# Depthwise convolution as full-array matmuls with block-diagonal taps, with its jobs reordered

## Chip, core and metric

The kernel runs on one core of one Trainium2 chip. The metric is the device time of one execution in microseconds (us), as the median over several executions. Engines are named as in the profile: PE is TensorE (PEld its weight loads), DVE is VectorE, ACT is ScalarE, POOL is GpSimd, SP is SyncE.

## The reference, cut to what matters

```python
# x: (8, 32, 32, 64), float32
x = x + L0(group_norm(x))
x = x + L1(group_norm(x))

def L0(s):                                   # advection-diffusion block
    g  = relu(bn(dwconv3x3(s, wg)))          # two depthwise 3x3 convolutions
    g1 = relu(bn(dwconv3x3(s, wg1)))
    gy, gx = sobel(s)                        # reflect padding
    Dx, Dy = 1 / (gy*gy/4 + 1), 1 / (gx*gx/4 + 1)
    # coefficients D, c0, cm_x, cp_x, cm_y, cp_y, E from g, g1, Dx, Dy
    for _ in range(5):
        h_new = D * (c0*h0 - 2*E*h + cm_x*roll(h, 1, W) + cp_x*roll(h, -1, W)
                     + cm_y*roll(h, 1, C) + cp_y*roll(h, -1, C)) + D * 0.4 * s
        h0, h = h, h_new
    return relu(bn(h))

def L1(s):                                   # dense 3x3 conv, ternary weights
    w_q = alpha(W) * ternary(W)              # alpha: mean of the kept |W|
    return relu(conv3x3(s, w_q) + b)
```

## The kernel before, in words

The batch of 8 images is two tiles t = 0, 1 of four images. A tile is [128 partitions = 32 rows x 4 images, 2048 = 32 columns x 64 channels]. Each engine runs a program written out by hand, strictly in order, and waits on semaphores. The work falls into a setup (group norm, Sobel, both depthwise convolutions, coefficients; to about 135 us for both tiles, part of it beside the first steps), ten steps of five products each (`ORDER` = (k, t) pairs; DVE multiplies into a ring of three buffers, PE adds the products up by transposing them into PSUM), and a tail (second group norm, dense convolution, output).

**PSUM slots.** PSUM is cut into four slots of 1024 columns. Every piece of PE work that is read by another engine is a job of `job_table()`: a name and a slot, listed in the order in which PE does them. Before a job, PE waits until all earlier jobs of its slot were read (`take`, semaphore `slot_free`); a reader frees a slot with the instruction that reads it (`frees`) or, where several instructions read, with a small memset after them (`leave`). Since PE is in order, a job whose slot is not free holds up all jobs behind it.

**Jobs of the setup, per tile t.** `gy_t_h`, `gx_t_h`: Sobel halves, computed by PE from `hi_s` and `lo_s` (a split of the normalised input that only one tile at a time can use; PE matmuls at L985), squared by ACT (`sobel_square`) into `coef[t, 0]` and `coef[t, 1]`. `t2_t_h`: the input transposed with (4 channels x 32 columns) on the partitions, copied by ACT to `sT` (`to_depthwise`). `cv_t_q`, four quarters: the depthwise convolutions, copied with ReLU by ACT into g and g1 (`to_natural`, two instructions a quarter). `wsum` and `alpha`: tiny matmuls that sum over partitions for the ternary weights; DVE's `ternary()` waits for `wsum`, and DVE computes 1/n from `alpha`.

**Depthwise before.** A channel's 3x3 filter is a banded 32x32 matrix along the columns for each dy. Channels are cut into 4 row groups a of 16 channels cg. For each cg and dy, four matmuls run, one per a, each on its own 32 partitions: stationary `sT` 32x128, moving 32x64 (two convolutions x 32 output columns), each a into its own PSUM bank. They are float32, and every one shows as two MATMUL records in the profile (96 instructions give 192 records). One call `depthwise(t, h)` does 8 of the 16 channels cg and fills the two slots of two quarters at once, after four bias matmuls (L1002, `ones_r` times `shift_rows`). ACT first multiplies the taps, in place, by the batch norm's scale (`scale_taps`, one instruction per cg and convolution, 128x96).

**The memory that is shared.** `taps_m` lies in tile 1's `coef[1, 3:5]` until the coefficients of tile 1 are made. `first_two[0]` and `first_two[1]` lie over `hi_s` and `lo_s`: DVE's `first_source(0)` and ACT's `to_natural(1, q)` write there and wait for PE's last Sobel job, `gx_1_1`.

**DVE's setup program.** `denominator(0)` (waits for the squares), `ternary()`, `split_lo(1)` (writes `lo_s` of tile 1), `newton(0)` (waits for `reciprocal_first(0)` on ACT), `diffusivities(0)` (signals `sb_ready`), the alpha arithmetic, `divergence(0)` (waits until all four quarters `cv_0_q` were read, and for ACT's `d_of(0)`), `over_channels`, `scaled_g`, `source(0)`, `plus_columns`, `minus_columns`, `first_source(0)`, `denominator(1)` (waits for ACT's squares of tile 1 and its shifted copy into `coef[1, 2]`), step (0, 0), `newton(1)`, `diffusivities(1)`, step (1, 0), and so on.

Of the kernel before, what the change touches and what calls it, by code (L numbers as in the profile page):

```python
# [14 lines left out]
B, H, W, C = 8, 32, 32, 64  # L15
# [27 lines left out]
def job_table():  # L43
# [35 lines left out]
def network(nc, x, wide_taps, norms, matrices, out_cols, conv_w, out):  # L79
# [11 lines left out]
    with ExitStack() as ctx:  # L91
# [45 lines left out]
        taps_m = coef[:, 1, 3:5, :].rearrange("p a n -> p (a n)")[:, 0:CG * 6 * W]\  # L137
# [177 lines left out]
        def _(act):  # L315
# [63 lines left out]
            def to_natural(t, q):  # L379

                name = f"cv_{t}_{q}"
                wait_job(act, name)
                if t:
                    wait_job(act, "gx_1_1")
                src = slot_ap(name).rearrange("p (a g v w) -> p v w a g", a=2, v=2, w=W)
                rows, groups = slice(2 * (q % 2), 2 * (q % 2) + 2), slice(8 * (q // 2), 8 * (q // 2) + 8)
                for v, g in enumerate((gN, g1N)):
                    dst = g[t].rearrange("p (w a g) -> p w a g", a=CP, g=CG)[:, :, rows, groups]
                    ins = copy(dst, src[:, v], ACT.Relu)
                frees(ins, name)  # L390
# [65 lines left out]
            for b, k, m, dx in ((0, 0, 0, 0), (0, 1, 0, 1), (0, 1, 1, 0), (1, 0, 0, 2), (1, 0, 1, 1), (1, 1, 1, 2)):  # L456
                copy(dense_m[64 * k:64 * k + 64, b, :, 64 * m:64 * m + 64], tern[64 * k:64 * k + 64, :, dx, :])\
                    .then_inc(dense_m_ready, 1)
            act.wait_ge(dense_m_ready, 6)
            for q in range(4):  # L460
                to_natural(1, q)
# [91 lines left out]
        def _(dve):  # L553
# [338 lines left out]
            source(0)  # L892
            columns_made = plus_columns(0)
# [46 lines left out]
        def _(pe):  # L940
# [50 lines left out]
            def depthwise(t, h):  # L991

                pe.wait_ge(taps_ready, 16 * (h + 1))
                pe.wait_ge(shift_ready, 2)
                pe.wait_ge(ones_r_ready, 1)
                pe.wait_ge(s_pads, 2 * TILES)
                wait_reader(pe, f"t2_{t}_{h}")
                banks = [take(f"cv_{t}_{2 * h + a // 2}")[:, (a % 2) * BANK:(a % 2 + 1) * BANK] for a in range(CP)]
                shifts = shift_rows[:, :].rearrange("p (g v a) -> p g v a", v=2, a=CP)
                for a in range(CP):  # L1000
                    columns = shifts[:, 8 * h:8 * h + 8, :, a].unsqueeze(3).broadcast_to([128, 8, 2, W])
                    mm(banks[a], ones_r[:, :], columns, start=True, stop=False, skip_group_check=True)  # L1002
                for j in range(8):
                    for dy in range(3):
                        for a in range(CP):
                            p = slice(W * a, W * a + W)
                            ins = mm(banks[a][:, j * 2 * W:(j + 1) * 2 * W], sT[t][p, 8 * h + j, dy * BT:dy * BT + 128],  # L1007
                                     taps_m[p, 8 * h + j, dy, :, :].rearrange("p v n -> p (v n)"),
                                     start=False, stop=(dy == 2), skip_group_check=True)
                            if (j, dy) == (7, 2) and a % 2:  # L1010
                                ins.then_inc(pe_job, 1)
# [142 lines left out]
            depthwise(0, 1)  # L1154
            pe.wait_ge(kept_ready, 1)
            small("alpha", 2, ones[:, :], wred[:, 3:5])
            for g in range(2):
                for h in range(2):
                    sobel(1, g, h)
# [3 lines left out]
            depthwise(1, 1)  # L1163
            last = None
# [44 lines left out]
def banded(np, taps):  # L1209

    wide = np.zeros((CG, CP, W, 3, 2, W), taps[0].dtype)
    for v, wg in enumerate(taps):
        for dx in range(3):
            for w_out in range(W):
                w_in = w_out + dx - 1
                if 0 <= w_in < W:
                    for a in range(CP):
                        wide[:, a, w_in, :, v, w_out] = wg[:, dx, a * CG:(a + 1) * CG].T
    return np.ascontiguousarray(wide.reshape(4, 4, 128, 3 * 2 * W).transpose(0, 2, 1, 3)).reshape(4, 128, -1)
# [48 lines left out]
```

## Time and profile before

| | us |
|---|---|
| median of 3 runs (lowest, highest) | 324.27 (321.98, 327.07) |
| the profiled execution | 327.07 |
| its span, first to last instruction | 324.1 |
| DVE busy | 270.0 |
| PE busy | 254.3 |
| ACT busy | 129.1 |

The profiled execution is the slowest of the three runs; 3 us of it lie outside the span. Times below are us from the span's start. A row of the timeline reads: start, duration (of the whole merged row), engine, source line, operation, what is written and read with shapes, how many instructions are merged, and in brackets how long the engine sat idle before the row and what released it. L325 is the helper through which ACT issues every activation, so ACT's rows are told apart by their tiles and shapes.

### The profile page before, as it was taken

The numbers are of one execution on the slowest core, as the hardware profiler recorded it, in microseconds if no ns is written. First come the engines' busy times: TensorE is split into PE (matmuls) and PEld (weight loads), VectorE is DVE, ScalarE is ACT, GpSimd is POOL, SyncE is SP. The second block draws the span as 40 slices with busy tenths as digits, with TensorE's granted clock in tenths as the row PEclk, the third lists the DMA queues.
The fourth block names the chain that finished last, engine by engine and source line by source line (L and its number), as shares of the span: only waits on it lengthen the run. The fifth ranks groups of instructions, "written<-read, shape, count | busy, mean of one in ns | idle before, by whom it ended". The sixth has DMA issues, their size and how long they took to land.

```text
span 324.1 us, 5181 instructions
## 1 busy us (share of the span) xinstructions
PE 254.3 (78%) x2252; PEld 228.0 (70%) x2252; DVE 270.0 (83%) x224; ACT 129.1 (40%) x198; POOL 7.2 (2%) x25
## 2 busy tenths in 40 slices
PE   0125779999887999997008999999999987788794
PEld 0114569797776996686008999998998977776683
DVE  1896343499899999579999999999999999997921
ACT  3235569905671252512002244152351150451943
POOL 1000000000000000001000001011010000000000
PEclk9999986557995589999656999999999999799999
DMA  7540000000000000000600003361951003000033
GB/s 255 167 157 0 0 0 5 1 2 2 0 2 2 2 2 0 0 2 0 129 0 2 0 2 65 67 129 18 231 111 35 1 0 131 0 2 0 0 129 129
DMA packets 5173, 14.44 MB, mean 45 GB/s; under 512 B 2336, under 2 KB 2336, under 8 KB 4128
## 3 DMA queue, kind: packets, MB, share of 16 engines
q0 software_dynamic: 720, 5.24, 8.0%
q1 hardware_dynamic: 4144, 8.16, 7.7%
q10 hardware_dynamic: 288, 0.72, 0.7%
q8 instruction: 17, 0.28, 0.3%
q14 instruction: 4, 0.03, 0.0%
HBM read 6.79 MB, written 2.10 MB: 27 GB/s over the span
## 4 chain that ended last, share of the span: by engine, by line
DVE 34%; PE 12%; issue 3%; ACT 1%; DVEq 0%; ACTq 0%
DVE ring L796 21%; PE psum L1048 5%; PE psum L1121 4%; DVE first_two L872 3%; DVE stats L809 2%; PE psum L956 2%; DVE coef L839 2%; DVE coef L804 1%; DVE coef L755 1%; DVE coef L771 1%; DVE first_two L576 1%; DVE coef L850 1%; ACT coef L325 0%; DVE lo L845 0%; DVE mv L812 0%
## 5 line engine op out<-in xcount | busy, mean ns | idle before, releaser
L796 DVE TENSOR_TENSOR ring<-coef,state 128x2048 f32<-128x2048 f32 x51 | 113.5, 2290 | 6.2 <-ACT state L325 5.1
L1048 PE MATMUL psum<-mats,ring 128*128 128x128 f32 x816 | 96.0, 277 | 7.0 <-DVE ring L796 6.9
L1048 PEld LDWEIGHTS psum<-mats,ring 128*128 128x128 f32 x816 | 90.9, 143 | 10.6 <-DVE ring L796 10.2
L325 ACT ACTIVATE state<-psum 128x1024 f32<-128x1024 f32 x36 | 35.1, 1024 | 94.2 <-PE psum L1048 60.0
L1007 PEld LDWEIGHTS psum<-coef,state 32*128 32x128 f32 x768 | 36.1, 289 | 2.0 <-issue 2.0
L1007 PE MATMUL psum<-coef,state 32*128 32x64 f32 x768 | 36.8, 378 | 0.0
L1048 PE MATMUL psum<-mats,first_two 128*128 128x128 f32 x144 | 20.7, 306 | 18.6 <-DVE first_two L576 18.6
L576 DVE SCALAR_TENSOR_TENSOR coef<-coef 128x2048 f32<-128x2048 f32 x15 | 34.4, 2291 | 0.4
L1048 PEld LDWEIGHTS psum<-mats,first_two 128*128 128x128 f32 x144 | 19.0, 161 | 18.9 <-issue 18.8
L325 ACT ACTIVATE coef<-psum 128x512 f32<-128x512 f32 (+1 forms) x22 | 17.2, 792 | 33.6 <-PE psum L1007 21.4
L985 PE MATMUL psum<-hi_s,sobel_m 128*128 128x512 f32 (+2 forms) x48 | 21.1, 443 | 7.0 <-DVE lo_s L638 5.8
L1121 PE MATMUL psum<-hi,dense_m 128*128 128x512 f32 x48 | 19.4, 404 | 0.5 <-DVE lo L845 0.5
L985 PE MATMUL psum<-lo_s,sobel_m 128*128 128x512 f32 (+2 forms) x48 | 19.6, 430 | 0.0
L1121 PE MATMUL psum<-lo,dense_m 128*128 128x512 f32 x48 | 18.9, 393 | 0.0
L985 PEld LDWEIGHTS psum<-hi_s,sobel_m 128*128 128x128 f32 x48 | 11.4, 237 | 10.0 <-issue 8.1
L325 ACT ACTIVATE coef<-coef 128x2048 f32<-128x2048 f32 (+1 forms) x8 | 13.8, 1754 | 10.8 <-DVE coef L716 10.7
L956 PE MATMUL psum<-mats,state 128*128 128x128 f32 x128 | 16.4, 284 | 0.3 <-ACT state L325 0.3
L956 PEld LDWEIGHTS psum<-mats,state 128*128 128x128 f32 x128 | 15.3, 149 | 0.6 <-ACT state L325 0.5
L325 ACT ACTIVATE ring<-state 128x2048 f32<-128x2048 f32 x4 | 11.3, 2827 | 7.6 <-DVE state L618 5.8
L985 PEld LDWEIGHTS psum<-lo_s,sobel_m 128*128 128x128 f32 x48 | 11.2, 233 | 1.9
L850 DVE TENSOR_TENSOR coef<-coef 128x512 f32<-128x512 f32 (+1 forms) x6 | 5.2, 869 | 8.3 <-ACT coef L325 8.3
L872 DVE TENSOR_TENSOR first_two<-coef,state 128x2048 f32<-128x2048 f32 x5 | 11.5, 2291 | 0.0
(123 smaller groups left out, 265.1 us busy)
## 6 DMA issues: line engine op xcount, KB each, us to landing
first_two<-coef POOLq DMA_DIRECT2D x5, 1024.0 KB, 7.1
coef<-in_x SPq DMA_DIRECT2D x2, 1024.0 KB, 5.8
coef<-in_wide_taps SPq DMA_DIRECT2D x4, 384.0 KB, 4.2
ring<-in_x SPq DMA_DIRECT2D x2, 512.0 KB, 6.4
ring<-in_x SPq DMA_DIRECT2D x1, 1024.0 KB, 9.0
out<-coef SPq DMA_DIRECT2D x2, 512.0 KB, 3.1
out<-coef SPq DMA_DIRECT2D x4, 256.0 KB, 2.5
mats<-in_matrices ACTq DMA_DIRECT2D x1, 384.0 KB, 6.1
```

Of the source, the lines that this page charges most:

```text
L325: return nc.scalar.activation(dst, src, func, **kw)
L576: return V.scalar_tensor_tensor(out=out_ap, in0=in0, scalar=scalar, in1=in1, op0=op0, op1=op1)
L796: V.tensor_tensor(wc(ring[:, slot, :]), wc(coef[:, t, a, :]), h_at(t, k, dw, dc), ALU.mult)\
L809: ins = V.bn_stats(stats[:, b, h, :], x1[:, :, :, b])
L839: V.tensor_scalar(to[64 * (1 - k):64 * (1 - k) + 64, k:k + PAIRS, :, b], x1[p, :, :, b], gn2[p, t, 3, b:b + 1], gn2[p, t, 4, b:b + 1], ALU ...
L850: V.tensor_tensor(part(coef[:, t, 3, :], t, h), part(coef[:, t, 0, :], t, h), part(coef[:, t, 2, :], t, h), ALU.add).then_inc(sum_ready, 1)
L872: V.tensor_tensor(wc(first_two[t][:, :]), wc(coef[:, t, A0, :]), h_at(t, k), ALU.mult)\
L956: ins = nc.tensor.transpose(dst[:, j * 128:j * 128 + 128], src, ident)
L985: ins = mm(dst[:, bank * BANK + to * C:bank * BANK + (to + count) * C], sobel_m[:, m, :], part[:, frm * C:(frm + count) * C], start=(i == ...
L1007: ins = mm(banks[a][:, j * 2 * W:(j + 1) * 2 * W], sT[t][p, 8 * h + j, dy * BT:dy * BT + 128], taps_m[p, 8 * h + j, dy, :, :].rearrange("p ...
L1048: ins = mm(slot_ap(name)[:, (j % 8) * 128:(j % 8) * 128 + 128], src[:, j * 128:j * 128 + 128], ident, is_transpose=True, start=first and j ...
L1121: ins = mm(to, dense_m[:, b, dy, :], rows[:, j0 + b:j0 + b + 4, dy * BT:dy * BT + 128], start=(n == 0), stop=(n == len(steps) - 1))
```

## The change

The four 32-row matmuls per cg and dy become one 128-row matmul: the moving operand is a block-diagonal matrix 128x256 (two convolutions x 4 row groups x 32 columns) with zeros off the diagonal. `taps_m` grows from 3,072 to 12,288 numbers a partition, fills `coef[1, 0:6]`, and is loaded whole. `depthwise` now does one quarter (4 channels cg, 12 matmul instructions of 128x256) after two bias matmuls, into one slot. Each `scale_taps` instruction covers 128x384 instead of 128x96. Since `coef[1, 0:3]` now holds taps, tile 1's Sobel squares come after its first two quarters. The jobs are reordered:

```diff
-             ("t2_0_1", 3), ("gx_0_0", 0), ("gx_0_1", 1), ("cv_0_0", 2), ("cv_0_1", 3), ("wsum", 0), ("cv_0_2", 0),
-             ("cv_0_3", 1), ("alpha", 2), ("gy_1_0", 3), ("gy_1_1", 2), ("gx_1_0", 3), ("gx_1_1", 2), ("t2_1_0", 0),
-             ("t2_1_1", 1), ("cv_1_0", 2), ("cv_1_1", 3), ("cv_1_2", 2), ("cv_1_3", 3)]
+             ("t2_0_1", 3), ("gx_0_0", 0), ("gx_0_1", 1), ("cv_0_0", 2), ("wsum", 3), ("cv_0_1", 3), ("cv_0_2", 0),
+             ("cv_0_3", 1), ("alpha", 0), ("t2_1_0", 2), ("t2_1_1", 3), ("cv_1_0", 1), ("cv_1_1", 2), ("gy_1_0", 0),
+             ("gy_1_1", 3), ("gx_1_0", 0), ("gx_1_1", 3), ("cv_1_2", 1), ("cv_1_3", 2)]
...
-        taps_m = coef[:, 1, 3:5, :].rearrange("p a n -> p (a n)")[:, 0:CG * 6 * W]\
+        taps_m = coef[:, 1, 0:6, :].rearrange("p a n -> p (a n)")\
...
@@ ACT, setup
             wrap(0, 0, s_halo)
+            d_of(0)
             to_natural(0, 2)
             to_natural(0, 3)
-            d_of(0)
-            for g in range(2):
-                for h in range(2):
-                    sobel_square(1, g, h)
             to_depthwise(1, 0)
             to_depthwise(1, 1)
-            wait_reader(act, "gx_1_0")
-            wait_reader(act, "gx_1_1")
-            copy(coef[:, 1, 2, :], coef[:, 1, 1, :], bias=(1.0 + 2 * DT) * S).then_inc(shifted_ready, 1)
             wrap(1, 0, s_halo)
...
+            for g in range(2):
+                for h in range(2):
+                    sobel_square(1, g, h)
             act.wait_ge(dense_m_ready, 6)
-            for q in range(4):
-                to_natural(1, q)
+            to_natural(1, 0)
+            wait_reader(act, "gx_1_0")
+            wait_reader(act, "gx_1_1")
+            copy(coef[:, 1, 2, :], coef[:, 1, 1, :], bias=(1.0 + 2 * DT) * S).then_inc(shifted_ready, 1)
+            to_natural(1, 1)
+            to_natural(1, 2)
+            to_natural(1, 3)
             reciprocal_first(1)
@@ DVE, setup: the five lines of the alpha arithmetic, with leave("alpha"), move
@@ from ahead of divergence(0) to behind source(0)
@@ PE, depthwise
-                for j in range(8):
-                    for dy in range(3):
-                        for a in range(CP):
-                            p = slice(W * a, W * a + W)
-                            ins = mm(banks[a][:, j * 2 * W:(j + 1) * 2 * W], sT[t][p, 8 * h + j, dy * BT:dy * BT + 128],
+                    for j in range(2):
+                        cg = first + j
+                        to = dst[:, (2 * bank + j) * 256:(2 * bank + j + 1) * 256]
+                        for dy in range(3):
+                            ins = mm(to, sT[t][:, cg, dy * BT:dy * BT + 128],
+                                     taps_m[:, cg, dy, :, :].rearrange("p v n -> p (v n)"),
@@ PE, setup
             small("wsum", 1, ones[:, :], wred[:, 0:1])
             depthwise(0, 1)
+            depthwise(0, 2)
+            depthwise(0, 3)
             pe.wait_ge(kept_ready, 1)
             small("alpha", 2, ones[:, :], wred[:, 3:5])
-            for g in range(2):
-                for h in range(2):
-                    sobel(1, g, h)
             to_depthwise(1, 0)
             to_depthwise(1, 1)
             depthwise(1, 0)
             depthwise(1, 1)
+            for g in range(2):
+                for h in range(2):
+                    sobel(1, g, h)
+            depthwise(1, 2)
+            depthwise(1, 3)
```

PE between the last Sobel job of tile 0 and the first depthwise work, before (L1002 bias, L1007 taps, L950 `wsum`):

```order
L985 MATMUL psum<-lo_s,sobel_m 128x64
L1002 MATMUL psum<-shift_rows,ones_r 128x512 x4
L1007 MATMUL psum<-coef,state 128x64 x96
L950 MATMUL psum<-wred,ones 128x1
L1002 MATMUL psum<-shift_rows,ones_r 128x512 x4
L1007 MATMUL psum<-coef,state 128x64 x96
```

The same place after (L1005 bias, L1011 taps, L951 `wsum`):

```order
L986 MATMUL psum<-lo_s,sobel_m 128x64
L1005 MATMUL psum<-shift_rows,ones_r 128x512
L1011 MATMUL psum<-coef,state 128x256 x6
L1005 MATMUL psum<-shift_rows,ones_r 128x512
L1011 MATMUL psum<-coef,state 128x256 x6
L951 MATMUL psum<-wred,ones 128x1
```

`wsum` stands behind one quarter of the convolution instead of behind two.

PE at tile 1's first Sobel job, before: `alpha` (L950), and the Sobel job on its heels, with what each row waits for:

```order
L1007 MATMUL psum<-coef,state 128x64 x96
L950 MATMUL psum<-wred,ones 128x2 [waits slot_free2,kept_ready]
L985 MATMUL psum<-hi_s,sobel_m 128x512 [waits slot_free3,s_lo]
L985 MATMUL psum<-lo_s,sobel_m 128x512
L985 MATMUL psum<-hi_s,sobel_m 128x512
```

The same job after: ahead of it stand the last transposes of tile 1 (L957) and the quarters 0 and 1 of tile 1:

```order
L957 MATMUL psum<-mats,ring 128x128 x7
L1005 MATMUL psum<-shift_rows,ones_r 128x512 [waits s_pads,slot_free2,ones_r_ready,slot_free1,shift_ready,taps_ready]
L1011 MATMUL psum<-coef,state 128x256 x6
L1005 MATMUL psum<-shift_rows,ones_r 128x512
L1011 MATMUL psum<-coef,state 128x256 x6
L1005 MATMUL psum<-shift_rows,ones_r 128x512 [waits s_pads,slot_free2,ones_r_ready,shift_ready,taps_ready]
L1011 MATMUL psum<-coef,state 128x256 x6
L1005 MATMUL psum<-shift_rows,ones_r 128x512
L1011 MATMUL psum<-coef,state 128x256 x6
L986 MATMUL psum<-hi_s,sobel_m 128x512 [waits slot_free0,s_lo]
```

The Sobel jobs of tile 1 moved behind the transposes and two quarters, and the first of them takes slot 0, whose job ahead of it is `alpha`.

DVE from the source (L577, reads `state`) over the alpha arithmetic (L889, L890, and L581, which frees `alpha`'s slot) to step (0, 0) (L797), after, with what each row waits for:

```order
L577 SCALAR_TENSOR_TENSOR coef<-coef,state 128x2048 [waits dve_step]
L889 RECIPROCAL wred<-psum 128x1 [waits pe_job]
L890 TENSOR_TENSOR wred<-psum,wred 128x1 [waits dve_step]
L581 MEMSET wred 128x1 [waits alpha_ready]
L772 TENSOR_TENSOR coef<-coef 128x2048
L896 TENSOR_SCALAR rs_in<-outp 128x1 [waits outp_in]
L577 SCALAR_TENSOR_TENSOR coef<-coef 128x2048 [waits dve_step,rs_asked]
L577 SCALAR_TENSOR_TENSOR first_two<-coef,state 128x2048 [waits pe_job,source_ready]
L577 SCALAR_TENSOR_TENSOR coef<-coef 128x2048 [waits slot_free3,shifted_ready,slot_free0]
L797 TENSOR_TENSOR ring<-coef,state 128x2048 [waits s_halo,pe_job,dve_step,u_ready]
```

Before, the three rows of the alpha arithmetic stood ahead of `divergence(0)`, nine large DVE instructions earlier.

## Rows read from the trace of the kernel before

**Rows 1.** The page's part 1: busy time, share and instructions of each engine.

```profile
PE 254.3 (78%) x2252; PEld 228.0 (70%) x2252; DVE 270.0 (83%) x224; ACT 129.1 (40%) x198; POOL 7.2 (2%) x25
```

**Rows 2.** Timeline of DVE, from the denominator of tile 0 to step (1, 0).

```profile
48.99 2.29 DVE L576 SCALAR_TENSOR_TENSOR coef<-coef 128x2048 f32<-128x2048 f32 x1
60.52 0.16 DVE L674 TENSOR_SCALAR wred<-psum 128x1 f32<-128x1 f32 x1 [9.24 <-PE psum L950]
...
66.84 9.27 DVE L576 SCALAR_TENSOR_TENSOR coef<-coef 128x2048 f32<-128x2048 f32 x4
...
78.48 0.17 DVE L881 RECIPROCAL wred<-psum 128x1 f32<-128x1 f32 x1
...
79.05 2.16 DVE L723 TENSOR_TENSOR coef<-coef 128x1920 f32<-128x1920 f32 x1
...
82.30 2.23 DVE L727 TENSOR_TENSOR coef<-ring 128x1984 f32<-128x1984 f32 x1 [0.81 <-ACT coef L325]
...
100.92 2.28 DVE L771 TENSOR_TENSOR coef<-coef 128x2048 f32<-128x2048 f32 x1
...
105.52 2.29 DVE L576 SCALAR_TENSOR_TENSOR first_two<-coef,state 128x2048 f32<-128x2048 f32 x1
107.72 2.29 DVE L576 SCALAR_TENSOR_TENSOR coef<-coef 128x2048 f32<-128x2048 f32 x1
...
116.97 4.49 DVE L796 TENSOR_TENSOR ring<-coef,state 128x2048 f32<-128x2048 f32 x2 [0.22 <-PE psum L1048]
121.38 9.27 DVE L576 SCALAR_TENSOR_TENSOR coef<-coef 128x2048 f32<-128x2048 f32 x4
...
139.43 2.29 DVE L796 TENSOR_TENSOR ring<-coef,state 128x2048 f32<-128x2048 f32 x1 [5.10 <-ACT state L325]
```

**Rows 3.** Timeline of PE: depthwise bursts, tile 1's Sobel, transposes, divergence.

```profile
48.70 1.13 PE L1002 MATMUL psum<-shift_rows,ones_r 128*128 128x512 f32 x4 [2.17 <-ACT coef L325]
49.77 10.13 PE L1007 MATMUL psum<-coef,state 32*128 32x64 f32 x192
...
74.02 0.77 PE L985 MATMUL psum<-hi_s,sobel_m 128*128 128x512 f32 x1
...
83.25 0.47 PE L985 MATMUL psum<-hi_s,sobel_m 128*128 128x512 f32 x1 [0.94 <-ACT coef L325]
...
87.29 1.97 PE L956 MATMUL psum<-mats,ring 128*128 128x128 f32 x16
...
90.91 5.59 PE L1007 MATMUL psum<-coef,state 32*128 32x64 f32 x192
...
114.94 8.97 PE L1048 MATMUL psum<-mats,ring 128*128 128x128 f32 x80
...
133.28 1.88 PE L1038 MATMUL psum<-coef,mats 128*128 128x512 f32 x4
```

**Rows 4.** Windows: PE, PEld, DVE, ACT, POOL busy; granted clock, DMA share, GB/s.

```profile
91.00:96.60 5.60, 5.50 (x192) 5.36 (x192) 5.53 (x4) 3.62 (x12) 0.00 (x0) 1.00 0.01 3
101.00:111.50 10.50, 10.50 (x194) 10.36 (x193) 10.43 (x7) 0.00 (x0) 0.00 (x0) 0.50 0.01 2
124.00:140.00 16.00, 16.00 (x65) 9.19 (x63) 10.55 (x12) 7.26 (x10) 0.00 (x0) 1.00 0.00 0
16.00:20.00 4.00, 0.64 (x2) 0.50 (x2) 3.93 (x4) 0.36 (x2) 0.00 (x0) 1.00 0.96 330
```

**Rows 5.** Timeline of ACT: tap scaling, reciprocal, quarters, D, squares, shifted copy.

```profile
51.02 2.22 ACT L325 ACTIVATE coef<-coef,scales 128x96 f32<-128x96 f32 x8
...
55.17 1.91 ACT L325 ACTIVATE coef<-coef 128x2048 f32<-128x2048 f32 x1
...
62.58 0.63 ACT L325 ACTIVATE coef<-psum 128x512 f32<-128x512 f32 x1
...
78.47 3.72 ACT L325 ACTIVATE coef<-coef 128x2048 f32<-128x2048 f32 x2 [2.73 <-DVE coef L716]
...
85.54 1.03 ACT L325 ACTIVATE coef<-psum 128x1024 f32<-128x1024 f32 x1 [1.52 <-PE psum L985]
```

More of the change, by code:

```diff
@@ L384, in to_natural @@
                     wait_job(act, "gx_1_1")
-                src = slot_ap(name).rearrange("p (a g v w) -> p v w a g", a=2, v=2, w=W)
-                rows, groups = slice(2 * (q % 2), 2 * (q % 2) + 2), slice(8 * (q // 2), 8 * (q // 2) + 8)
+                src = slot_ap(name).rearrange("p (g v a w) -> p v w a g", v=2, a=CP, w=W)
                 for v, g in enumerate((gN, g1N)):
-                    dst = g[t].rearrange("p (w a g) -> p w a g", a=CP, g=CG)[:, :, rows, groups]
+                    dst = g[t].rearrange("p (w a g) -> p w a g", a=CP, g=CG)[:, :, :, 4 * q:4 * q + 4]
                     ins = copy(dst, src[:, v], ACT.Relu)
@@ L879, in _ @@
             diffusivities(0)
+            divergence(0)
+            channels_made = over_channels(0)
+            g_made = scaled_g(0)
+            channels_made()
+            g_made()
+            source(0)
             wait_job(dve, "alpha")
@@ L885, in _ @@
             leave("alpha")
-            divergence(0)
-            channels_made = over_channels(0)
-            g_made = scaled_g(0)
-            channels_made()
-            g_made()
-            source(0)
             columns_made = plus_columns(0)
@@ L989, in sobel, with depthwise @@
                 ins.then_inc(pe_job, 1)
-            def depthwise(t, h):
-                pe.wait_ge(taps_ready, 16 * (h + 1))
+            def depthwise(t, q):
+                name = f"cv_{t}_{q}"
+                pe.wait_ge(taps_ready, 8 * (q + 1))
                 pe.wait_ge(shift_ready, 2)
@@ L996, in depthwise @@
                 pe.wait_ge(s_pads, 2 * TILES)
-                wait_reader(pe, f"t2_{t}_{h}")
-                banks = [take(f"cv_{t}_{2 * h + a // 2}")[:, (a % 2) * BANK:(a % 2 + 1) * BANK] for a in range(CP)]
-                shifts = shift_rows[:, :].rearrange("p (g v a) -> p g v a", v=2, a=CP)
-                for a in range(CP):
-                    columns = shifts[:, 8 * h:8 * h + 8, :, a].unsqueeze(3).broadcast_to([128, 8, 2, W])
-                    mm(banks[a], ones_r[:, :], columns, start=True, stop=False, skip_group_check=True)
-                for j in range(8):
-                    for dy in range(3):
-                        for a in range(CP):
-                            p = slice(W * a, W * a + W)
-                            ins = mm(banks[a][:, j * 2 * W:(j + 1) * 2 * W], sT[t][p, 8 * h + j, dy * BT:dy * BT + 128],
-                                     taps_m[p, 8 * h + j, dy, :, :].rearrange("p v n -> p (v n)"),
+                wait_reader(pe, f"t2_{t}_{q // 2}")
+                dst = take(name)
+                for bank in range(2):
+                    first = 4 * q + 2 * bank
+                    columns = shift_rows[:, 2 * CP * first:2 * CP * (first + 2)].unsqueeze(2)\
+                        .broadcast_to([128, 4 * CP, W])
+                    mm(dst[:, bank * BANK:(bank + 1) * BANK], ones_r[:, :], columns, start=True, stop=False,
+                       skip_group_check=True)
+                    for j in range(2):
[4 more added lines that the diff above has]
+                                     taps_m[:, cg, dy, :, :].rearrange("p v n -> p (v n)"),
                                      start=False, stop=(dy == 2), skip_group_check=True)
-                            if (j, dy) == (7, 2) and a % 2:
-                                ins.then_inc(pe_job, 1)
+                ins.then_inc(pe_job, 1)
             def divergence(t, h):
@@ L1209, in banded @@
 def banded(np, taps):
-    wide = np.zeros((CG, CP, W, 3, 2, W), taps[0].dtype)
+    wide = np.zeros((CG, CP, W, 3, 2, CP, W), taps[0].dtype)
     for v, wg in enumerate(taps):
@@ L1217, in banded @@
                     for a in range(CP):
-                        wide[:, a, w_in, :, v, w_out] = wg[:, dx, a * CG:(a + 1) * CG].T
-    return np.ascontiguousarray(wide.reshape(4, 4, 128, 3 * 2 * W).transpose(0, 2, 1, 3)).reshape(4, 128, -1)
+                        wide[:, a, w_in, :, v, a, w_out] = wg[:, dx, a * CG:(a + 1) * CG].T
+    return np.ascontiguousarray(wide.reshape(4, 4, 128, 3 * 2 * 128).transpose(0, 2, 1, 3)).reshape(4, 128, -1)
 def norm_layout(np, rows):
```

## The prediction

> **What bounds the kernel now.** The page's busy times come first: DVE is busy for 270.0 us, PE for 254.3, ACT for 129.1 [rows 1]. The chain of waits, followed back from the end, stays in the steps and doesn't reach the setup, where the whole change lies. For that I read DVE's timeline [rows 2]: it sits idle for 9.24 us until `wsum` arrives at 60.52, and from there to 139.43 it waits for only 0.81, 0.22 and 5.10 us. So DVE's own program is the path, and the question for every edit is when DVE gets past a wait. Then PE's timeline [rows 3], for what the convolution costs and where the Sobel jobs stand, the windows [rows 4], for the clock beside it, and ACT's timeline [rows 5].
>
> **One quarter of the convolution, after.** Its 12 instructions give 24 records of 256 columns, after two bias matmuls. The nearest row is divergence, also float32 over the full array: 4 records of 512 columns in 1.88 us [rows 3], 0.47 each, so 0.235 for 256 columns and 5.6 us for 24. The four bias matmuls took 1.13 us, so two take 0.55. A quarter: 6.2 us, at full clock. Before, two quarters took 5.59 us at full clock and 10.13 at low clock [rows 3], so per quarter the new form is about twice as dear at equal clock. What speaks for it is the clock: 101.00 to 111.50, a burst of 32-row matmuls with PE busy throughout, was granted 0.50, which is 1.2 GHz, while 124.00 to 140.00, full-array float32, was granted 1.00, 2.4 GHz; but 91.00 to 96.60 had 1.00 with 32-row matmuls, having followed on Sobel work [rows 4]. I take full clock where PE comes from full-array work without a pause. Bounds for a quarter: 5.7 us (0.215 a record, if only half of the divergence row's spacing beyond bare streaming counts) and 11.9 (all at low clock, double the middle value less the bias's share).
>
> The Trainium skill, "TensorE: Matmul & The Clock Gate", section "Measured speedup vs the span model", speaks against this change: four 32-row matmuls packed into the array run 3.07 times as fast as in sequence. Taken as the price of leaving the packing, by that ratio a quarter would cost 8.6 us (3.07 times half of the 5.59 us burst) instead of my 6.2, and the whole would come out at about 348; the row with 512 columns, full array, says 6.2.
>
> **Taps: transfer and scaling.** The transfer grows from 4 x 384 KB to 4 x 1536 KB. In 16.00:20.00 the queues moved 330 GB/s [rows 4], which gives 4.8 us a piece: the four land at about 21, 26, 31 and 35 us instead of by 20. ACT wants the first at 20 and idles later before the first Sobel square, so this is hidden; priced at zero, and at up to 1 us if the rate is half of that. Scaling: 8 instructions of 96 columns took 2.22 us. 2048 columns took 1.91 and 1024 took 1.03 [rows 5], so a column costs 0.86 ns and 288 more cost 0.25 us. Of the 32 instructions the first 8 and the next 4 lie in ACT's idle time; the 12 between the last squares of tile 0 and the reciprocal push the latter: its end was 55.17 + 1.91 = 57.1, and becomes 57.1 + 12 x 0.25 = 60.1. The last 8 with reorder(1) end 5 us later than the 62.58 at which the first quarter was copied out: 67.6.
>
> **Tile 0, DVE.** The first burst waited for taps until 48.70 with PE idle for 2.17 us [rows 3]; after, only the first 4 channels must be scaled, so PE goes on at 46.5. Quarter 0 ends at 52.7, `wsum` at 53.3. DVE resumes at 53.4 instead of 60.52. Ternary weights and the low half's split took 66.84 - 60.52 = 6.3, so it would be at `newton(0)` at 59.7, but the reciprocal comes at 60.1: 60.2 instead of 66.84, a **lead of 6.6 us**. `sb_ready` follows 11.6 us later (78.48 less 66.84) at 71.8.
>
> There the lead goes. ACT now does `d_of(0)` ahead of the last two quarters' copies and waits in it for `sb_ready`. 71.8 + 3.72 [rows 5] + two quarters at 0.98 (four in the 1.96 from 62.58, two instructions each) = 77.5. PE is no hindrance: quarters 1 to 3 end at 59.8, 66.0 and 72.2. `divergence(0)` starts at 77.5 instead of 79.05, DVE having idled 5.7 us. It needs no second wait for D (0.81 saved). From 79.05 to 100.92, less 0.81, are 21.1 us: source ends at 98.6; the alpha arithmetic, 0.57 (79.05 less 78.48), ends at 99.1. Before, the same work was done at 100.92, so the lead is now 1.8 us.
>
> **Tile 1, the new wait.** The first Sobel job of tile 1 takes slot 0, whose job before is `alpha`, and `alpha`'s slot is freed by DVE's memset behind `source(0)`: at 99.1. PE, in order, has done `alpha` (76.6, when the third quarter's copy frees slot 0), transposes and quarters 0 and 1 of tile 1 by 93 to 96 and stands still; behind it wait all Sobel jobs, two quarters, and the first step's sums. Sobel took 87.29 - 74.02 less 0.94 waited = 12.3 us, begun at low clock (a record of 0.77 us where the one at 83.25 has 0.47 [rows 3]). PE comes from an idle stretch again, so 12.3, bounded below by 10.6. It ends at **111.5, where before it was done by 87.29**.
>
> DVE reaches `first_source(0)` 4.6 us after the alpha arithmetic, at 103.7, and waits there for `gx_1_1` until 111.6: 7.9 us that were nothing before, since Sobel was 18 us early. It ends at 113.8. ACT: last square 1.03, quarter 0 of tile 1 0.98, shifted copy 1.91: 115.4. `denominator(1)` 115.5 to 117.8. Step (0, 0) starts at 117.8 instead of 110.0: **+7.8**.
>
> PE: quarter 2 of tile 1 needs slot 1, freed by the copy of quarter 0 at 113.6. Two quarters, 12.4: 126.0. Then the source and the first product, 16 transposes each at 8.97/5 = 1.8 [rows 3]: 129.6. DVE's fourth product waits for that (the ring has three buffers); the third was ready at 124.5. Two products at 2.25: `newton(1)` starts at 134.1 instead of 121.38, **+12.7**. The chain behind it is the same as before: diffusivities, ACT's `d_of(1)`, the copy of the state (the 5.10 us at 139.43 [rows 2]), step (1, 0). PE's divergence of tile 1 also starts later but still ends its first half before `sb_ready`. Everything after moves by the same.
>
> **Sum.** DVE's place against before, step by step: -6.6 at `newton(0)`; +5.7 (wait for the quarters) -0.8 (wait for D) = -1.8 behind the alpha arithmetic; +7.9 (wait for Sobel) +1.7 (wait for the shifted copy) = +7.8 at step (0, 0); +5.1 less the 0.2 of before (fourth product) = +12.7 at `newton(1)` and after. I round it to +12.5, since each term was taken at its middle and two of them, quarter and Sobel, have more room below. On the profiled execution, 327.07, that is 339.6; on the median of the runs, 324.27, it is **337** (336.8).
>
> **Rivals.** (1) The loss stays small enough to be none: slower by under 2%. Its mechanism is the slack in front of step (1, 0). If the 5.10 us wait there is not tied to `newton(1)` and soaks up the delay, 12.5 - 5.1 = 7.4; with Sobel at full clock (-1.7) and quarters at 5.7 us (-1.0 for the two that count) 4.7: 329. It decides for "same" where the delay at step (1, 0) is below 6.5 us. For it: two halves of that wait are ACT's and PE's. Against it: `d_of(1)` waits for `sb_ready`, which moves with DVE. (2) The block on slot 0 isn't binding because PE comes late or the alpha part early. Even then PE gets to the Sobel jobs at 94 to 96, ends them at 106, DVE's denominator ends at 113, PE's quarters at 121: +7 or so, 331. The lead at `wsum` cannot return, since tile 0's `d_of(0)` takes it first. (3) The convolution runs at low clock for half of its time: records of 0.35 us, between 0.235 and 0.47, and a quarter of 8.7. For it: PE pauses twice on this stretch, before tile 1's Sobel jobs and before quarter 2. Then quarter 3 of tile 0 ends at 81.2 and `divergence(0)` starts 4.7 us later, and the last two quarters add 6: 12.5 + 10.7 = 23, 348. (4) Low clock in the convolution, 11.9 us a quarter: `divergence(0)` starts at 95, Sobel ends at about 134, and the last two quarters add 11: +46, 370. For it: three of four bursts before had it. (5) Faster: the order of the program is not the limit I think, `alpha` being freed early enough for Sobel to end by 103.7, and quarters of half my price (3.1 us, 0.11 a record, the transposes' spacing). Then step (0, 0) starts 1.8 us early and the fourth product doesn't wait: 322 at best, and for over 2% a term would have to be missing from this list.
>
> **How the numbers follow.** Forecast 337: 0.78, with its own spread of 332 to 342 (quarter 5.7 to 7, Sobel 10.6 to 13, taps late by 1). Rival 1: 0.06. Rival 2: 0.05. Rival 3: 0.05. Rival 4: 0.04. Rival 5: 0.02. The range reaches down to rival 2 and up towards rival 3: 330 to 344. About 2% is what a measurement of this kernel tells from no change, 6.5 us here. Slower by over 2%: the forecast nearly whole, most of 2, 3, 4: 0.87. Within: 0.10. Faster: 0.03.
>
> **What the changed profile would show.** DVE's first wait for `wsum` shorter, resuming near 53.4; a wait of some 6 us before `divergence(0)` on ACT; PE idle until DVE's memset near 99 and Sobel of tile 1 behind it; DVE idle some 8 us before `first_two`, on PE's Sobel line, and some 4 us before the fourth product; quarters at 6.2 us with a granted clock of 1.00. It would be wrong if the convolution's window shows 0.50, if PE idles elsewhere, or if the time at which step (1, 0) starts, 139.43 before, has moved by less than 8 us.

## The result and the profile after

| | before | after |
|---|---|---|
| median (lowest to highest), us | 323.69 (321.98 to 327.07) | 341.24 (340.45 to 341.94) |
| profiled execution, us | 327.07 | 342.05 |
| its span | 324.1 | 340.2 |
| DVE, PE, ACT busy | 270.0, 254.3, 129.1 | 270.1, 258.7, 137.3 |

The change makes the kernel slower: the ratio is 1.056, 95% interval 1.053 to 1.059. Executions of the kernel before fall into two groups, at 322 to 325 and 326 to 329 us, and this ratio compares with the shorter group alone; what makes the groups is looked at below. The median of before is over four executions here, 323.69, and over three ahead of the prediction, 324.27. The forecast was 337, range 330 to 344.

Timeline of DVE in the changed kernel; columns as ahead of the rows of before. The rows answer to [rows 2].

```profile
53.00 0.16 DVE L675 TENSOR_SCALAR wred<-psum 128x1 f32<-128x1 f32 x1 [1.17 <-PE psum L951]
...
60.63 9.27 DVE L577 SCALAR_TENSOR_TENSOR coef<-coef 128x2048 f32<-128x2048 f32 x4 [1.34 <-ACT coef L325]
...
78.05 2.16 DVE L724 TENSOR_TENSOR coef<-coef 128x1920 f32<-128x1920 f32 x1 [5.82 <-ACT ring L325]
...
99.55 0.06 DVE L581 MEMSET wred<- 128x1 f32 x1
...
112.34 2.29 DVE L577 SCALAR_TENSOR_TENSOR first_two<-coef,state 128x2048 f32<-128x2048 f32 x1 [8.13 <-PE psum L986]
116.34 2.29 DVE L577 SCALAR_TENSOR_TENSOR coef<-coef 128x2048 f32<-128x2048 f32 x1 [1.71 <-ACT coef L325]
...
131.10 4.50 DVE L797 TENSOR_TENSOR ring<-coef,state 128x2048 f32<-128x2048 f32 x2 [5.73 <-PE psum L1051]
135.51 9.27 DVE L577 SCALAR_TENSOR_TENSOR coef<-coef 128x2048 f32<-128x2048 f32 x4
...
153.56 11.10 DVE L797 TENSOR_TENSOR ring<-coef,state 128x2048 f32<-128x2048 f32 x5 [5.11 <-ACT state L325]
```

The story can be read off the brackets. `wsum` arrives 7.5 us earlier (53.00, [rows 2] 60.52), and `newton(0)` starts 6.2 us earlier. Then four waits that were not there, or hardly: 5.82 us for the last two quarters, 8.13 for tile 1's Sobel, 1.71 for the shifted copy, 5.73 before the fourth product (0.22 before). `newton(1)` starts at 135.51, 14.1 us later than [rows 2], and step (1, 0) at 153.56, also 14.1 later.

Timeline of PE in the changed kernel, the counterpart of [rows 3]: a bank of the convolution, tile 1's first and last Sobel matmuls, and the first two rows and a later bank of quarter 2.

```profile
47.21 2.75 PE L1011 MATMUL psum<-coef,state 128*128 128x256 f32 x12
49.62 0.57 PE L1005 MATMUL psum<-shift_rows,ones_r 128*128 128x512 f32 x1
...
99.76 0.76 PE L986 MATMUL psum<-hi_s,sobel_m 128*128 128x512 f32 x1 [7.38 <-DVE wred L581]
...
111.96 0.28 PE L986 MATMUL psum<-lo_s,sobel_m 128*128 128x64 f32 x1
114.42 0.45 PE L1005 MATMUL psum<-shift_rows,ones_r 128*128 128x512 f32 x1 [2.18 <-ACT first_two L325]
114.71 4.44 PE L1011 MATMUL psum<-coef,state 128*128 128x256 f32 x12
...
119.20 2.75 PE L1011 MATMUL psum<-coef,state 128*128 128x256 f32 x12
```

The releaser of tile 1's Sobel is `DVE wred L581`, the memset at 99.55 that frees `alpha`'s slot: PE stood for 7.38 us with the first half of tile 1's convolution done. A bank of 12 records takes 2.41 us from start to start (47.21 to 49.62), 0.20 a record; with its bias 2.8, so a quarter is 5.6 us. The first bank after the pause of 2.18 us takes 4.44.

Windows of the changed kernel (PE, PEld, DVE, ACT, POOL busy; granted clock, DMA share, GB/s), the counterpart of [rows 4]:

```profile
54.00:60.00 6.00, 6.00 (x29) 5.28 (x29) 5.14 (x6) 5.97 (x8) 0.00 (x0) 1.00 0.01 3
95.00:100.00 5.00, 0.24 (x1) 0.27 (x2) 4.82 (x6) 0.00 (x0) 0.00 (x0) 0.50 0.00 0
100.00:112.00 12.00, 12.00 (x48) 9.91 (x48) 4.17 (x3) 3.08 (x3) 0.00 (x0) 0.80 0.00 0
115.00:122.00 7.00, 7.00 (x26) 5.81 (x25) 5.62 (x3) 2.19 (x4) 0.00 (x0) 0.76 0.01 2
116.00:118.00 2.00, 2.00 (x6) 1.62 (x5) 1.66 (x1) 1.18 (x3) 0.00 (x0) 0.50 0.00 0
```

In tile 0's full-array convolution the clock is 1.00 (54:60). It is 0.50 after PE's idle stretch and comes back during Sobel (0.80 on the mean). It falls once more in the first bank of quarter 2 (0.50 in 116:118) and comes back by the second (0.76 on the mean of 115:122).

ACT's first scaled taps, counterpart of [rows 5]: 0.52 us an instruction, after 0.60 us of waiting for the larger transfer.

```profile
21.23 4.16 ACT L325 ACTIVATE coef<-coef,scales 128x384 f32<-128x384 f32 x8 [0.60 <-DMA coef<-in_wide_taps]
```

### The profile page after: what moved, and what is told of

It is laid out like the page before. It is cut to its first block and busy times, and to the rows that moved or that the text cites. A ratio compares the mean times of both kernels' runs of the same rounds, so it can differ in the third digit from the quotient of the medians.

```text
span 340.2 us, 4036 instructions
## 1 busy us (share of the span) xinstructions
PE 258.7 (76%) x1676; PEld 228.2 (67%) x1676; DVE 270.1 (79%) x224; ACT 137.3 (40%) x198; POOL 7.3 (2%) x25
## 5 line engine op out<-in xcount | busy, mean ns | idle before, releaser
L797 DVE TENSOR_TENSOR ring<-coef,state 128x2048 f32<-128x2048 f32 x51 | 113.5, 2288 | 11.7 <-PE psum L1051 6.4
L1051 PE MATMUL psum<-mats,ring 128*128 128x128 f32 x816 | 94.5, 274 | 8.5 <-DVE ring L797 8.1
L1051 PEld LDWEIGHTS psum<-mats,ring 128*128 128x128 f32 x816 | 89.1, 141 | 12.3 <-DVE ring L797 12.0
L1011 PE MATMUL psum<-coef,state 128*128 128x256 f32 x192 | 45.7, 390 | 0.0
L1011 PEld LDWEIGHTS psum<-coef,state 128*128 128x128 f32 x192 | 37.7, 196 | 5.4
L577 DVE SCALAR_TENSOR_TENSOR coef<-coef 128x2048 f32<-128x2048 f32 x15 | 34.4, 2291 | 3.4 <-ACT coef L325 3.1
L1051 PE MATMUL psum<-mats,first_two 128*128 128x128 f32 x144 | 19.0, 290 | 18.6 <-DVE first_two L577 18.6
L1051 PEld LDWEIGHTS psum<-mats,first_two 128*128 128x128 f32 x144 | 17.5, 151 | 19.1 <-issue 19.0
L986 PEld LDWEIGHTS psum<-hi_s,sobel_m 128*128 128x128 f32 x48 | 11.3, 236 | 16.1 <-issue 14.1
L1124 PE MATMUL psum<-hi,dense_m 128*128 128x512 f32 x48 | 20.4, 424 | 0.5 <-DVE lo L846 0.5
L1124 PE MATMUL psum<-lo,dense_m 128*128 128x512 f32 x48 | 19.8, 413 | 0.0
L325 ACT ACTIVATE coef<-coef,scales 128x384 f32<-128x384 f32 x32 | 16.7, 603 | 0.6 <-DMA coef<-in_wide_taps 0.6
L957 PE MATMUL psum<-mats,state 128*128 128x128 f32 x128 | 16.1, 282 | 0.3 <-ACT state L325 0.3
L957 PEld LDWEIGHTS psum<-mats,state 128*128 128x128 f32 x128 | 15.1, 147 | 0.6 <-ACT state L325 0.5
```

The costliest lines, as they stand in the source:

```text
L325: return nc.scalar.activation(dst, src, func, **kw)
L577: return V.scalar_tensor_tensor(out=out_ap, in0=in0, scalar=scalar, in1=in1, op0=op0, op1=op1)
L797: V.tensor_tensor(wc(ring[:, slot, :]), wc(coef[:, t, a, :]), h_at(t, k, dw, dc), ALU.mult)\
L957: ins = nc.tensor.transpose(dst[:, j * 128:j * 128 + 128], src, ident)
L986: ins = mm(dst[:, bank * BANK + to * C:bank * BANK + (to + count) * C], sobel_m[:, m, :], part[:, frm * C:(frm + count) * C], start=(i == ...
L1011: ins = mm(to, sT[t][:, cg, dy * BT:dy * BT + 128], taps_m[:, cg, dy, :, :].rearrange("p v n -> p (v n)"), start=False, stop=(dy == 2), sk ...
```

## Experiments

Times are medians; the ratio is to the kernel before on the same chip. "newton(1)" is the start of that DVE block, the last point of the setup: 121.4 us in the first profile of before, 135.5 after. e1 to e3 ran on one chip, e4 to e7 on another. The executions of before behind the first three ratios are all of the shorter group (322.1 to 323.9 us); behind the last four, six are of each group (322.5 to 324.5 and 325.9 to 326.8). Against the shorter six alone, whose median is 323.3, e4 is 0.9% slower, e5 0.4% faster, e6 0.7% and e7 0.8% slower.

| run | edit | us | ratio (95%) | newton(1) |
|---|---|---|---|---|
| e1_alpha_back | after, alpha arithmetic ahead of divergence(0) | 331.25 | 1.0245 (1.021 to 1.028) | 126.5 |
| e2_quarters_first | after, d_of(0) behind the last quarters | 336.6 | 1.041 (1.037 to 1.045) | 131.6 |
| e3_both | both | 327.28 | 1.011 (1.005 to 1.017) | 122.6 |
| e4_slots | e3, quarters 2 and 3 of tile 1 in slots 0 and 3 | 326.21 | 1.002 (0.998 to 1.007) | 117.8 |
| e5_transpose_first | e4, to_depthwise(1, 0) ahead of d_of(0) | 322.12 | 0.986 (0.978 to 0.995) | 115.7 |
| e6_wsum_first | BEFORE, `wsum` ahead of the first burst | 325.56 | 1.004 (1.000 to 1.009) | 119.8 |
| e7_wsum_dof | e6, d_of(0) ahead of the last quarters | 325.93 | 0.997 (0.993 to 1.001) | 119.9 |

### e1: the slot of alpha

```diff
             diffusivities(0)
-
-            divergence(0)
+            wait_job(dve, "alpha")
...
+            leave("alpha")
+
+            divergence(0)
```

> The changed kernel with one edit: VectorE's alpha arithmetic and its freeing of slot 0 stand ahead of divergence(0) again. Theory of the blocked slot: tile 1's Sobel starts right behind quarter 1, at 92.4 us instead of 99.8, at full clock, and ends near 103; first_source(0) waits for nothing, the fourth product starts near 120, newton(1) near 124.5 instead of 135.5, and the time falls by 11 us to 330. Rival, that the full-array form, its taps and their scaling are the cost: the time stays within 1% of 341.

Measured: 331.25, 10.0 less than the changed kernel. DVE of e1:

```profile
77.75 0.17 DVE L882 RECIPROCAL wred<-psum 128x1 f32<-128x1 f32 x1 [5.52 <-PE psum L951]
...
107.30 2.29 DVE L577 SCALAR_TENSOR_TENSOR coef<-coef 128x2048 f32<-128x2048 f32 x1 [1.01 <-ACT coef L325]
...
122.05 4.49 DVE L797 TENSOR_TENSOR ring<-coef,state 128x2048 f32<-128x2048 f32 x2 [5.73 <-PE psum L1051]
126.46 9.27 DVE L577 SCALAR_TENSOR_TENSOR coef<-coef 128x2048 f32<-128x2048 f32 x4
```

The wait of 8.13 us before `first_source(0)` is gone. Six moved lines of VectorE code carry more than half of the loss; the full-array form, its taps and their scaling are in e1 unchanged, so the rival falls. Part of the gain is the clock: without the pause ahead of it tile 1's Sobel ran at full clock, 10.2 us (92.95 to 103.19) instead of the 12.5 of the changed kernel. The 5.73 us before the fourth product is still there: two quarters stand ahead of the first step's sums, and the first bank behind the pause again ran slowly (4.21 us). newton(1) came 2 us later than expected, 1.5 of it for that bank (4.21 instead of 2.75).

### e2: what delayed the freeing

```diff
-            d_of(0)
             to_natural(0, 2)
             to_natural(0, 3)
+            d_of(0)
```

> The changed kernel with one edit: d_of(0) stands behind to_natural(0, 2) and (0, 3) on ScalarE, as before the change. Theory of the chain (d_of, last quarters, divergence, source, alpha, slot 0, Sobel): divergence(0) starts at 72.7 us instead of 78.0, then waits about 1.2 for D, so alpha's slot is freed 4.1 us earlier and all behind moves by the same: 337. Rival, that something else than VectorE's chain holds Sobel back: the time doesn't move, 341.

Measured: 336.6, 4.6 less. DVE of e2:

```profile
72.73 2.16 DVE L724 TENSOR_TENSOR coef<-coef 128x1920 f32<-128x1920 f32 x1 [0.60 <-ACT ring L325]
...
76.30 2.23 DVE L728 TENSOR_TENSOR coef<-ring 128x1984 f32<-128x1984 f32 x1 [1.14 <-ACT coef L325]
...
108.45 2.29 DVE L577 SCALAR_TENSOR_TENSOR first_two<-coef,state 128x2048 f32<-128x2048 f32 x1 [8.45 <-PE psum L986]
...
131.61 9.27 DVE L577 SCALAR_TENSOR_TENSOR coef<-coef 128x2048 f32<-128x2048 f32 x4
```

`divergence(0)` starts at 72.73 as expected (72.7), and the wait for Sobel remains at its full length (8.45) but ends 3.9 us earlier (108.45 instead of 112.34). Cause and effect run from DVE's chain over the slot to Sobel and back to DVE.

### e3: both

> Both edits together. Theory of the blocked slot: TensorE gets to alpha at 72 us instead of 77, Sobel of tile 1 runs from about 86.6 to 97, step (0, 0) starts near 104.4, the fourth product near 114 (two quarters still stand ahead of the first sum on TensorE), newton(1) near 118.4: 321 to 324, level with the kernel before or 1% below. If the gains of the two edits only add up (11 and 4): 326. If the form is the cost: well above 330.

Measured: 327.28. The two gains added up (10.0 and 4.6 from 341.2 give 326.6), as the second case said, and missed the 321 to 324 of the first. PE of e3:

```profile
77.98 0.45 PE L1005 MATMUL psum<-shift_rows,ones_r 128*128 128x512 f32 x1 [3.43 <-ACT state L325]
78.27 4.44 PE L1011 MATMUL psum<-coef,state 128*128 128x256 f32 x12
...
103.18 0.45 PE L1005 MATMUL psum<-shift_rows,ones_r 128*128 128x512 f32 x1 [2.18 <-ACT first_two L325]
```

My hand schedule had overlooked that ACT now does `d_of(0)` ahead of tile 1's first transposed copy: PE waited 3.43 us for it, and its next bank ran at low clock (4.44). Sobel ended at 101 instead of 97, and DVE waited 4.05 us before the fourth product.

### e4 and e5: the two pauses of PE

```diff
-             ("gy_1_1", 3), ("gx_1_0", 0), ("gx_1_1", 3), ("cv_1_2", 1), ("cv_1_3", 2)]
+             ("gy_1_1", 3), ("gx_1_0", 0), ("gx_1_1", 3), ("cv_1_2", 0), ("cv_1_3", 3)]
```

> The kernel of e3 with quarters 2 and 3 of tile 1 in slots 0 and 3 instead of 1 and 2, so that quarter 2 needn't wait until quarter 0 was copied out. Theory (two quarters stand ahead of the first sum on TensorE, and a pause ahead of them): the pause of 2.18 us behind Sobel goes, VectorE's wait before the fourth product falls from 4.05 to about 1.9 us, newton(1) starts 2.2 us earlier, time 325 against 327.3. Rival, that the fourth product waits for something else: 327.

Measured: 326.21 over ten executions, from 323.0 to 327.4. The pause of 2.18 us is gone and the wait fell to 1.71 in the profile. But that execution, at 323.0, was the shortest of the ten: its first bank behind the pause of 3.43 us took 2.75 us where e3's took 4.44. The gain of 1.1 us in the medians is smaller than the spread, so e4 by itself is inconclusive; the wait in its profile is not:

```profile
113.34 4.49 DVE L797 TENSOR_TENSOR ring<-coef,state 128x2048 f32<-128x2048 f32 x2 [1.71 <-PE psum L1051]
117.75 9.26 DVE L577 SCALAR_TENSOR_TENSOR coef<-coef 128x2048 f32<-128x2048 f32 x4
```

The fifth run takes the other pause away:

```diff
             to_natural(0, 2)
             to_natural(0, 3)
+            to_depthwise(1, 0)
             d_of(0)
-            to_depthwise(1, 0)
             to_depthwise(1, 1)
```

> e4 with to_depthwise(1, 0) ahead of d_of(0) on ScalarE. In e3 TensorE stood 3.43 us before tile 1's quarter 0, behind ScalarE's d_of(0), and its first bank of matmuls then ran at low clock (4.44 us instead of 2.75). Expected: D comes 1.5 us later for VectorE, quarter 0 starts 3.3 us earlier at full clock, Sobel of tile 1 ends near 96 instead of 101, first_source(0) waits for nothing, the fourth product neither, newton(1) near 117.5 instead of 122.6: 322. If VectorE's own chain takes it all back: 325.

Measured: 322.12 (320.8 to 322.3): the fastest version of this study, with all its executions below the shortest of the 25 of before on this chip (322.54). The ratio of 0.986 counts long executions of before too; against the short ones the gain is 1.2 us, 0.4%, so what e5 shows is that the loss is gone, with little gained. PE starts quarter 0 of tile 1 at 73.53 after a pause of 0.44 us. DVE of e5:

```profile
76.98 2.23 DVE L728 TENSOR_TENSOR coef<-ring 128x1984 f32<-128x1984 f32 x1 [2.58 <-ACT coef L325]
...
100.20 2.29 DVE L577 SCALAR_TENSOR_TENSOR first_two<-coef,state 128x2048 f32<-128x2048 f32 x1
102.40 2.28 DVE L577 SCALAR_TENSOR_TENSOR coef<-coef 128x2048 f32<-128x2048 f32 x1
104.72 11.10 DVE L797 TENSOR_TENSOR ring<-coef,state 128x2048 f32<-128x2048 f32 x5
115.74 9.26 DVE L577 SCALAR_TENSOR_TENSOR coef<-coef 128x2048 f32<-128x2048 f32 x4
```

The price is the 2.58 us for D, 1.5 more than in e3, as expected; from there to `newton(1)` no row has a wait in brackets.

### e6 and e7: the lead without the new form

```diff
+            pe.wait_ge(ones_ready, 1)
+            pe.wait_ge(wabs_ready, 1)
+            small("wsum", 1, ones[:, :], wred[:, 0:1])
             depthwise(0, 0)
-            pe.wait_ge(ones_ready, 1)
-            pe.wait_ge(wabs_ready, 1)
-            small("wsum", 1, ones[:, :], wred[:, 0:1])
             depthwise(0, 1)
```

> The kernel BEFORE with wsum ahead of the first depthwise burst in the job list and on TensorE; 32-row matmuls kept. It separates the lead at wsum from the full-array form. Expected: ternary() starts near 51.3 us instead of 60.5, newton(0) near 57.3, but divergence(0) still waits for quarter 3, which TensorE finishes at about 74 at low clock: it starts near 76 instead of 79; behind it TensorE's second half of tile 1 holds the fourth product near 117: newton(1) moves by less than 1 us, time within 1% of the kernel before. If VectorE were the only bound: 321 against 325.

Measured: 325.56, ratio 1.004 (1.000 to 1.009): no change that this measurement can tell. DVE of e6:

```profile
57.77 9.27 DVE L576 SCALAR_TENSOR_TENSOR coef<-coef 128x2048 f32<-128x2048 f32 x4
...
75.67 2.16 DVE L723 TENSOR_TENSOR coef<-coef 128x1920 f32<-128x1920 f32 x1 [1.12 <-ACT ring L325]
...
115.34 4.49 DVE L796 TENSOR_TENSOR ring<-coef,state 128x2048 f32<-128x2048 f32 x2 [1.67 <-PE psum L1048]
119.75 9.27 DVE L576 SCALAR_TENSOR_TENSOR coef<-coef 128x2048 f32<-128x2048 f32 x4
```

`newton(0)` starts 9.1 us earlier than [rows 2]; 3.4 of it are left at `divergence(0)` and 1.6 at `newton(1)`. An early `wsum` is worth almost nothing while PE's second quarters and PE's half of tile 1 end when they did. [rows 2] is an execution of the long group, and e6's profile has low clock in the first burst as well (9.96 us).

> e6 with d_of(0) ahead of to_natural(0, 2) and (0, 3), the order of the changed kernel, where ScalarE has time for it since quarters 2 and 3 come late. It shows whether that order is bad in itself. Expected: divergence(0) near 76 as in e6 and no wait for D (0.8 to 1.0 us less), newton(1) again held by TensorE's fourth product: same as e6 within 0.5%. If the order itself costs: 2 us or more above e6.

Measured: 325.93, within 0.2% of e6. The wait for D is gone, the one before the fourth product grew to 2.94 us instead. The order `d_of(0)` ahead of the last quarters costs nothing where ACT would idle anyway; it cost 4.6 us in the changed kernel, where those quarters had long been computed.

### Four more profiles of the kernel before

> The kernel before, unchanged, for a second profile. The first profiled execution took 327.07 us where the others took 322 to 324, and its span grew by 16.1 us to the changed kernel's where the medians grew by 17.6. If the setup is the same in every execution, newton(1) starts at 121.4 us again and the missing 1.5 to 3 us lie elsewhere, in TensorE's clock in the tail or in the start; if the setup itself varies, newton(1) comes earlier.

Measured: 328.08, and `newton(1)` at 123.45: a start even later, not a difference in the tail.

> The kernel before, unchanged, profiled again. Its executions fall into a group of 322 to 324 us with a mean granted clock of 0.91 and one of 326 to 329 with 0.88 to 0.89; both profiles so far are of the second. Theory: in the short ones one more of the four 32-row bursts runs at full clock (5.6 us instead of 10.5), so newton(1) starts some 4 us earlier than 121 to 123. If the difference lies in the tail or in transfers, newton(1) starts at 121 again.

> As b2: another execution of the kernel before, to catch one of the short ones, with newton(1) near 118.

> As b2: another execution of the kernel before, to catch one of the short ones, with newton(1) near 118.

Measured: 322.87, 326.89 and 328.40. b2 is one of the short ones. Its first burst and what follows from it, PE and DVE:

```profile
49.99 5.59 PE L1007 MATMUL psum<-coef,state 32*128 32x64 f32 x192
```

```profile
56.00 0.16 DVE L674 TENSOR_SCALAR wred<-psum 128x1 f32<-128x1 f32 x1 [4.49 <-PE psum L950]
...
116.68 9.27 DVE L576 SCALAR_TENSOR_TENSOR coef<-coef 128x2048 f32<-128x2048 f32 x4
...
134.74 11.10 DVE L796 TENSOR_TENSOR ring<-coef,state 128x2048 f32<-128x2048 f32 x5 [5.11 <-ACT state L325]
```

In [rows 3] the same burst took 10.13 us, in b3 and b4 9.82 and 10.31, in before_again 10.52. In b2 it ran at full clock to its end, `wsum` came at 56.00, and `newton(1)` started 4.7 us earlier than in [rows 2]. So in these five profiles the short execution is the one whose first burst kept its clock. That the other short ones did so too is inferred, from one profile and from their mean clock: on the two chips of e1 to e7 it is 0.909 to 0.915 in every execution of before up to 324.5 us and 0.881 to 0.895 in every one from 325.9. Against b2, the changed kernel starts step (1, 0) 18.8 us later (153.56 less 134.74); the ratio of 1.056 makes 18.1 of 323. Against b2 e6 has no lead left either: its `newton(1)` at 119.75 is 3.1 us later.

## Why the prediction was right or wrong

The direction, the mechanism and its place were right; the size of the loss was predicted at 12.5 us and is 17.6 between the medians. Step by step:

- **Quarter of the convolution at 6.2 us.** Too dear: 5.6, just below the lower bound of 5.7, whose "bare streaming" has no row behind it. A record of 256 columns goes in 0.20 us, less than the 0.235 that I took from the divergence row. That row's 1.88 us contain the end of its last record: the next row of PE starts at 135.00, 1.72 us on, which makes 0.215. The clock was 1.00 wherever PE came from work at full clock without a pause. For 8 channels cg the new form needs four banks of 2.41 us, 9.6, against 5.59 for the packed one in [rows 3]: a ratio of 1.72. The Trainium skill ("TensorE: Matmul & The Clock Gate", "Measured speedup vs the span model") has 3.07 for moving operands of 512 columns; for this shape the measurement decides, and the third rival's 8.7 us a quarter is out.
- **Taps.** The scaling came out at the estimate (0.52 us against 0.28 plus 0.25). The transfer made ACT wait 0.60 us, inside its idle time. Low clock in the convolution (rivals 3 and 4) didn't come except in one bank, the first of quarter 2. With that bank, one of the prediction's signs of being wrong, 0.50 in the convolution's window, came true in part.
- **`newton(0)` at 60.2, `divergence(0)` at 77.5, alpha's slot freed at 99.1.** Measured 60.63, 78.05, 99.55. The whole setup ran about 0.5 us later from the start (43.76 instead of 43.20 at the second normalisation), which no step had; the same point lies at 43.44, 43.60 and 43.86 in three more profiles of before, so this need not be the change's doing.
- **Sobel of tile 1 on alpha's slot, to 111.5; wait of 7.9; step (0, 0) at 117.8.** Measured 112.2, 8.13, and 118.7. e1 shows that the blocked slot is the largest cause, and its size: 10.0 us for the whole kernel.
- **Two quarters ahead of the sums, fourth product at 129.6, `newton(1)` +12.7.** Measured 131.10 and +14.1. The two quarters took 13.0 us instead of 12.4 although each is 5.6 at full clock: PE paused 2.18 us ahead of them, and the first bank took 4.44 instead of 2.75. I had written down the pause and left its price out.
- **"Everything after moves by the same."** True to 321.73 us: there DVE's rows lie 14.13 us behind those of before (307.60). The dense convolution's start ran at low clock after, and at full clock before, and DVE's next row is 15.7 us behind (325.22 and 309.51), 1.6 more. Windows of after and of before at that place:

```profile
319.00:323.00 4.00, 4.00 (x16) 3.33 (x17) 3.44 (x3) 3.02 (x3) 0.00 (x0) 0.62 0.02 4
```

```profile
305.00:309.00 4.00, 4.00 (x23) 3.40 (x22) 3.31 (x3) 3.20 (x4) 0.00 (x0) 1.00 0.00 0
```

  That this is the change's doing isn't shown: of the five profiles of the kernel before, b2 and b4 have the low clock at this place too (b2: 0.59), the first one, before_again and b3 have not.
- **The step that came out worst is the last of the sum**, "on the median of the runs, 324.27, it is **337**". On the profiled executions the loss was 15.0 us (342.05 less 327.07), 2.5 more than the forecast's 12.5. Against the unrounded 12.7 it is +1.4 in the setup, +1.6 in the tail and +0.4 behind DVE's last row, less 1.1 outside the span (3.0 us before, 1.9 after). The other 2 us of the miss of 4.4 come from the move to the median. It took 2.8 us off the profiled time, as before's median lies 2.8 us below; but those lower executions are, as far as b2 shows, the ones whose first burst keeps its clock, and the changed kernel has no 32-row burst: its median lies only 0.8 us below its profiled time. Also, against an execution with low clock in that burst most of the lead of 6.6 us was the price of its low clock: in b2 `wsum` comes at 56.00, so the changed kernel leads by 3.0 there. The spread of 5 us among three executions was in the table, and I did not ask which of them the profile shows.
- **Rivals.** 1 (the slack before step (1, 0) takes it): no, that wait is 5.11 us as before and moved along. 2 (not binding): PE stood 7.38 us, so it was binding. Its claim that the lead can't return was half right: e1 alone still leaves 1.0245. 5 (faster): not in this order of jobs; e5 shows that the same matmuls, with three small moves, lose nothing and are 0.4% ahead of the short executions of before.

## What to carry to other kernels

When a job table gives a job's slot to a new one, look up which instruction frees it and where that stands now: here six lines of VectorE's program, moved out of the way of a wait, held up PE by 7.38 us, and with it everything behind in PE's queue. A lead at an early wait is worth only what is left of it at the last join; e6 kept 1.6 of 9.1 us against an execution of the long group. When a kernel's executions spread by more than the effects weighed, find out first which kind the profile shows, and make the sum against that kind alone.

## What the runs showed of the hardware

- In both forms of the convolution the clock fell only near a pause of PE. Ahead of the low bursts of the kernel before, PE had stood for 2.17 us (first burst, low in four of five profiles) or for 2.40 to 2.56 us (fourth burst, low in all five). The second burst began at the low clock, behind a low first burst or, in b2, a pause of 3.59 us. The third, with 0.61 us ahead of it, kept 1.00 in all five. The fall came during the pause, in the bias matmuls, or, in the first burst of three profiles, within a microsecond of the 32-row matmuls' start. The full-array form did the same: in the changed kernel PE resumed at 114.42 behind 2.18 us, the window 114:115 still has 1.00 and 116:118 has 0.50. Pauses of 3.43 (e4) and 2.18 us (e3, behind Sobel) also passed without it, so whether a pause costs is left to each execution.
- What differs between the forms is the return. PE was busy throughout at 0.50 in the second 32-row burst of before (63.00:73.60) and in the fourth (101.00:111.50 [rows 4]), and the clock was 1.00 again only during the full-array work behind it, Sobel or the transposes. In the full-array form the low clock was over by the start of the third bank, and the first bank took 3.52 to 4.44 us instead of 2.75 (after, e1, e2, e3). Why isn't shown.

```profile
63.00:73.60 10.60, 10.60 (x194) 10.36 (x193) 10.39 (x8) 2.24 (x8) 0.00 (x0) 0.50 0.01 2
```

- Four packed 32-row tiles did 8 channels cg in 5.59 us at full clock, the zero-padded full-array form in 9.6; where the packed form lost its clock it took 9.8 to 10.5, longer than the padded one at full clock.
- With the four transfers of 1536 KB under way the queues moved 436 GB/s in the window 20:24 and 424 in 24:28 of the changed kernel; the window 16:20 of before, with the 384 KB ones, had 330 [rows 4], and the same window after had 347.
